# Expert tile steps keyed by tile, free to fall into the next iteration, with new places

### Which function is being tuned?

```python
xz = einsum('bld,ed->ble', layernorm(x), in_proj_w)
x_ssm, z = split(xz, 2)
x_conv = silu(causal_conv(x_ssm, conv_w) + conv_b)
Bm, Cm, dt = split(x_proj(x_conv));  delta = softplus(dt)
# for each token:
h = exp(delta * A) * h + delta * Bm * x_conv
y = einsum('bdn,bn->bd', h, Cm)
# then
x = x + out_proj((y + D_param * x_conv) * silu(z))
t = layernorm(x)
w, idx = top2(softmax(t @ router_w.T + router_b));  w = w / sum(w)
x = x + sum_k(w[k] * (t @ expert_weights[idx[k]]))
```

### What was edited?

Expert steps are keyed by the number of the tile and no longer by iteration and index. For the iterations ahead of the last ones (tables EXPERTS and EXPERTS_LATE) a place of 64 or more now puts the step into the next iteration, at that place less 64, behind the scan steps of that place. Steps of one kind that meet in an iteration from two plans are sorted by tile and by place. All tables of places have new numbers; the expert tables have these:

```diff
     EXPERTS = {
-        "rows_T": [9.55, 12.08, 18.4, 21.22, 28.73, 31.2, 34.29, 40.69, 43.04, 49.92, 53.23, 62.71],
-        "rows_evict": [11.99, 12.7, 20.4, 24.39, 33.08, 34.42, 39.11, 42.23, 46.7, 52.92, 59.05, 65.33],
-        "expert": [12.95, 13.84, 18.76, 27.8, 33.76, 34.9, 40.91, 47.46, 52.88, 56.98, 59.44, 64.58],
-        "expert_evict": [14.9, 16.13, 23.63, 35.21, 37.04, 39.9, 46.28, 54.52, 60.49, 62.6, 66.9, 66.9],
-        "rows_store": [12.13, 17.38, 30, 35.82, 36.27, 45.33, 50.33, 56.59, 61.14, 61.37, 62.31, 65.15],
+        "rows_T": [8.15, 11.01, 18.55, 22.42, 29.03, 32.15, 34.6, 40.69, 43.04, 49.37, 53.58, 63.43],
+        "rows_evict": [10.55, 15.68, 20.94, 24.69, 32.53, 35.17, 38.52, 42.23, 46.19, 53.61, 58.65, 66.9],
+        "expert": [12.67, 15.2, 18.98, 27.8, 33.46, 35.02, 40.91, 47.06, 52.97, 58.29, 61.96, 64.89],
+        "expert_evict": [16.82, 16.97, 23.16, 32.29, 36.62, 38.9, 46.66, 53.52, 58.1, 62.95, 65.9, 68.89],
+        "rows_store": [14.01, 16.99, 32.89, 35.53, 38.08, 45.9, 49.78, 54.44, 59.8, 62.2, 65.43, 70.52],
     }
...
+    def tile_places(j):
+        if j not in EXPERT_PLAN or j > BLOCKS:
+            return []
+        g, lo, count = EXPERT_PLAN[j]
+        table = {BLOCKS - 1: EXPERTS_LATE, BLOCKS: EXPERTS_END}.get(j, EXPERTS)
+        return [(kind if table is EXPERTS else kind.split("_", 1)[1], FIRST_TILE[g] + lo + i, at)
+                for kind, places in table.items() for i, at in enumerate(places) if i < count]
+
     def experts_in(j):
-        if j not in EXPERT_PLAN:
-            return []
-        table = {BLOCKS - 1: EXPERTS_LATE, BLOCKS: EXPERTS_END}.get(j, EXPERTS)
-        return [(at, (kind.split("_", 1)[1] if table is not EXPERTS else kind, i)) for kind, places in table.items()
-                for i, at in enumerate(places) if i < EXPERT_PLAN[j][2]]
+        spots = {}
+        for of in (j - 1, j):
+            for kind, tile, at in tile_places(of):
+                if j == of + (at >= N * C and of < BLOCKS):
+                    spots.setdefault(kind, []).append((at - N * C * (j - of), tile))
+        return [(at, (kind, tile)) for kind, some in spots.items()
+                for at, tile in zip(sorted(at for at, _ in some), sorted(tile for _, tile in some))]
...
+    STEP_IN = {(s[0], s[1]): j for j in ITERATIONS for s in iteration(j) if s[0] in EXPERTS}
 
     def use_of(j, key):
+        j = STEP_IN.get(key, j)
         return USES[j, key]
```

More of the change, by code:

```diff
@@ L50, in mamba_moe_kernel @@
     ITERATIONS = range(-1, BLOCKS + 3)
-    TILE_STEP = {FIRST_TILE[g] + lo + i: (j, i) for j, (g, lo, n) in EXPERT_PLAN.items() for i in range(n)}
+    TILE_PLAN = {FIRST_TILE[g] + lo + i: (j, g, lo + i) for j, (g, lo, n) in EXPERT_PLAN.items() for i in range(n)}
     REGION = E * CAP
@@ L60, in mamba_moe_kernel @@
     COMBINE = {
-        "fetch": [7.35, 22.4, 40.3, 41.68],
-        "gather": [19.21, 20.41, 33.06, 35.43, 48.33, 52.85, 53.39, 61.42],
-        "store": [26.24, 36.34, 57.92, 64.13],
+        "fetch": [4.43, 17.04, 40.17, 40.6],
+        "gather": [11.56, 16.12, 31.02, 32.57, 43.03, 47.9, 48.84, 61.47],
+        "store": [26.67, 34.74, 58.02, 66.48],
     }
     POST = {
-        "load_res": [0, 4.56, 7.16, 13.35],
-        "y_T": [3.95, 4.16, 4.17, 4.17],
-        "y_skip": [5.28, 5.98, 8.38, 9.52],
@@ L69, in mamba_moe_kernel @@
[L69 to L86, removed]
+        "load_res": [0, 0, 4.39, 5.22],
+        "y_T": [4.09, 4.36, 4.77, 4.94],
+        "y_skip": [5.98, 6.88, 6.91, 7.86],
+        "y_gate": [8.01, 9.91, 10.46, 10.62],
+        "out_project": [9.87, 11.97, 14.54, 15.41],
+        "residual": [11.92, 15.14, 15.3, 18.87],
@@ new lines, in mamba_moe_kernel @@
+        "rstd2": [18.78, 23.21],
+        "store_x1": [11.29, 15.99, 17.29, 19.2],
+        "norm2": [18.33, 18.38, 22.18, 23.41],
+        "norm2_T": [17.86, 18.75, 23.8, 25.01],
+        "norm2_evict": [18.84, 21.65, 25.24, 26.15],
+        "router": [18.97, 20.45, 25.26, 26.71],
+        "gate_logits": [20.31, 22.52, 26.95, 28.12],
+        "gate_top": [30.54],
+        "gate_exp": [34.78],
+        "gate_sum": [33.69],
+        "gate_weights": [36.35],
+        "rank": [38.92],
+        "row_of": [40.65],
@@ L87, in mamba_moe_kernel @@
+        "weigh": [44.12, 49.05, 54.1, 61.57],
+        "scatter": [47.13, 51.25, 56.27, 66.9],
     }
     PREP = {
[L89 to L103, removed]
-        "dt_exp": [42.22],
[L105 to L110, removed]
@@ L111, in mamba_moe_kernel @@
-        "b_store": [53.72],
+        "load_x": [1.54, 1.96, 9.28, 11.21],
+        "norm_stat": [5.8, 5.99, 12.7, 14.95],
+        "norm_rstd": [8.51, 17.1],
+        "norm_apply": [10.52, 11.56, 17.95, 18.12],
+        "norm_T": [9.48, 9.92, 15.77, 16.87],
+        "norm_evict": [12.23, 14.15, 18.38, 18.5],
+        "project": [20.97, 22.97, 26.35, 30.55],
+        "z_project": [42.88, 44.17, 50.45, 55.41],
+        "conv_first": [24.51, 28.59, 30.56, 34.07],
+        "conv": [23.38, 24.44, 25.29, 27.86, 28.58, 29.11, 29.66, 30.29, 31.85, 33.3, 34, 34.48],
@@ L112, in mamba_moe_kernel @@
+        "conv_edge": [35.23],
+        "z_evict": [46.63, 48.71, 60.26, 61.66],
+        "silu_x": [37.99],
+        "silu_z": [63.66],
+        "dt_project": [39.25],
+        "dt_exp": [42.22],
+        "xp_project": [36.92],
+        "xp_evict": [39.85],
+        "c_T": [38.8],
+        "c_evict": [40.01],
+        "dt_plus": [42.15],
+        "b_scale": [43.89],
+        "b_store": [51.12],
     }
     EXPERTS = {
-        "rows_T": [9.55, 12.08, 18.4, 21.22, 28.73, 31.2, 34.29, 40.69, 43.04, 49.92, 53.23, 62.71],
@@ L115, in mamba_moe_kernel @@
-        "rows_load": [7.88, 8.35, 12.72, 19.32, 28.81, 32.99, 35.46, 36.93, 46.93, 51.49, 54.6, 55.73],
-        "rows_evict": [11.99, 12.7, 20.4, 24.39, 33.08, 34.42, 39.11, 42.23, 46.7, 52.92, 59.05, 65.33],
-        "expert": [12.95, 13.84, 18.76, 27.8, 33.76, 34.9, 40.91, 47.46, 52.88, 56.98, 59.44, 64.58],
-        "expert_evict": [14.9, 16.13, 23.63, 35.21, 37.04, 39.9, 46.28, 54.52, 60.49, 62.6, 66.9, 66.9],
-        "rows_store": [12.13, 17.38, 30, 35.82, 36.27, 45.33, 50.33, 56.59, 61.14, 61.37, 62.31, 65.15],
+        "rows_T": [8.15, 11.01, 18.55, 22.42, 29.03, 32.15, 34.6, 40.69, 43.04, 49.37, 53.58, 63.43],
@@ new lines, in mamba_moe_kernel @@
+        "rows_load": [4.34, 7.99, 11.71, 17.35, 31.63, 33.07, 35.69, 35.81, 46.96, 50.19, 51.88, 61.59],
+        "rows_evict": [10.55, 15.68, 20.94, 24.69, 32.53, 35.17, 38.52, 42.23, 46.19, 53.61, 58.65, 66.9],
+        "expert": [12.67, 15.2, 18.98, 27.8, 33.46, 35.02, 40.91, 47.06, 52.97, 58.29, 61.96, 64.89],
+        "expert_evict": [16.82, 16.97, 23.16, 32.29, 36.62, 38.9, 46.66, 53.52, 58.1, 62.95, 65.9, 68.89],
+        "rows_store": [14.01, 16.99, 32.89, 35.53, 38.08, 45.9, 49.78, 54.44, 59.8, 62.2, 65.43, 70.52],
@@ L120, in mamba_moe_kernel @@
     }
     EXPERTS_LATE = {
-        "late_rows_load": [4.73, 5.57, 12.47, 12.59, 15.37, 17.1, 18.14, 20.73, 21.08, 28.14, 30.93, 31.68, 32.36, 35.02, 35.83, 42.58, 45.4, 50.78, 51.16, 51.3, 54.72, 54.76, 57.91],
-        "late_rows_T": [8.98, 9.54, 12.36, 13.94, 18.9, 18.91, 22.66, 25.17, 26.35, 28.66, 31.04, 34.03, 34.6, 37.18, 41.88, 45.57, 46.01, 50.51, 53.94, 56.65, 57.83, 59.45, 60.43],
-        "late_rows_evict": [9.11, 12.13, 14.32, 14.77, 19.35, 21.47, 24.76, 26.07, 27.25, 31.93, 34.16, 36.88, 37.89, 40.86, 44.63, 49.2, 49.42, 53.8, 57.01, 59.05, 60.09, 61.04, 66.9],
@@ L125, in mamba_moe_kernel @@
-        "late_expert": [9.75, 11.81, 14.46, 16.22, 20.67, 22.23, 23.51, 27.64, 29.48, 32.04, 35.53, 36.98, 38.99, 40.67, 44.21, 48.12, 49.05, 51.95, 55.77, 59.59, 61.01, 62.96, 66.9],
-        "late_expert_evict": [11.94, 13.44, 18.27, 20.65, 22.9, 24.93, 29.41, 32, 34.09, 35.36, 38.73, 43.11, 44.9, 47.09, 47.8, 52.52, 53.34, 56.21, 60, 62.4, 66.9, 66.9, 66.9],
-        "late_rows_store": [9.8, 14.04, 16.46, 19.23, 28, 29.71, 30.16, 31.57, 33.09, 37.34, 38.19, 45.74, 45.79, 46, 48.78, 51.08, 51.94, 53.87, 57.95, 58.45, 63.07, 63.2, 64.14],
+        "late_rows_load": [4.62, 5.6, 9.37, 9.98, 12.55, 15.04, 18.7, 19.68, 20.33, 28.03, 31.53, 32.28, 32.5, 35.27, 38.68, 44.18, 46.94, 47.9, 52.38, 52.76, 54.42, 56.36, 57.7],
@@ new lines, in mamba_moe_kernel @@
+        "late_rows_T": [7.96, 9.94, 12.28, 12.63, 18.9, 18.91, 21.06, 22.24, 25.53, 27.13, 27.97, 32.73, 34.27, 36.45, 41.88, 45.27, 46.94, 50.51, 53.94, 55.65, 56.83, 58.45, 60.43],
+        "late_rows_evict": [9.11, 12.13, 13.48, 14.43, 19.05, 19.57, 24.74, 26.07, 26.37, 31.93, 33.49, 36.31, 37.21, 40.6, 45.42, 47.95, 50.78, 53.8, 57.01, 60.09, 60.61, 62.68, 66.9],
+        "late_expert": [8.11, 11.24, 13.58, 14.63, 20.67, 22.53, 26.15, 26.42, 29.78, 32.04, 34.78, 36.68, 38.99, 42.03, 45.3, 48.46, 50.44, 52.75, 54.86, 59.59, 61.01, 62.96, 66.9],
@@ L128, in mamba_moe_kernel @@
```

(69 more changed lines are left out.)

### What did one profiled run look like?

One profiled execution on the slowest core, in us unless ns is written; L12 is line 12 of the kernel. 1 busy time (PEld: TensorE's weight loads), 2 busy tenths in 40 slices (PEclk: granted clock), 3 DMA queues, 4 the chain that ended last, 5 costly groups with the idle time before them and its releaser, 6 DMA issues.

```text
span 2879.6 us, 34506 instructions
## 1 busy us (share of the span) xinstructions
PE 2370.9 (82%) x9510; PEld 1385.9 (48%) x9510; DVE 2256.9 (78%) x3144; ACT 1489.0 (52%) x2417; POOL 1811.0 (63%) x1418
## 2 busy tenths in 40 slices
PE   5668777797988989797988989798897979798886
PEld 2335344454545455454545555454555545454433
DVE  3889898898888879898888879898888978877300
ACT  3454555465564646465464656555564646534221
POOL 2455666556565867667675766767686766757532
PEclk8777777798999989898998989899998989899998
DMA  3772421223233434344353433444343334446866
GB/s 126 252 252 90 127 81 47 86 79 116 81 114 100 139 121 111 117 114 136 110 144 102 126 116 114 125 117 148 89 135 121 110 124 115 124 128 179 217 195 160
DMA packets 192570, 366.27 MB, mean 127 GB/s; under 512 B 22912, under 2 KB 22912, under 8 KB 192384
## 3 DMA queue, kind: packets, MB, share of 16 engines
q1 hardware_dynamic: 144272, 263.26, 28.3%
q0 software_dynamic: 28672, 67.13, 10.7%
q10 hardware_dynamic: 19440, 33.69, 3.2%
HBM read 212.73 MB, written 151.26 MB: 126 GB/s over the span
## 4 chain that ended last, share of the span: by engine, by line
PE 39%; DVE 23%; issue 17%; POOL 9%; ACT 9%; DMA 2%; DVEq 0%; SPq 0%; POOLq 0%; ACTq 0%
PE work L1168 27%; DVE h L1002 10%; DVE acc L1010 9%; PE hT L1173 6%; POOL u L717 6%; PE work L1173 3%; ACT decay L863 3%; DVE xc L1033 2%; PE work L1228 2%; ACT L863 1%; POOL x_out L817 1%; ACT xc L915 1%; ACT acc L872 1%; DMA row_scratch<-x_first,row_at 1%; DMA b_ring<-b_scratch 1%
## 5 line engine op out<-in xcount | busy, mean ns | idle before, releaser
L717 POOL TENSOR_TENSOR u<-xc,b_ring 128x1024 f32<-128x1024 f32 x512 | 1228.7, 2404 | 770.5 <-DVE h L1002 587.5
L863 ACT ACTIVATE decay<-dt,neg_a 128x512 f32<-128x512 f32 x1024 | 699.6, 689 | 646.3 <-DVE h L1002 643.2
L1173 PE MATMUL hT<-ident,h 128*128 128x128 f32 x4096 | 697.7, 305 | 392.7 <-DVE acc L1010 316.6
L1173 PEld LDWEIGHTS hT<-ident,h 128*128 128x128 f32 x4096 | 527.0, 156 | 683.6 <-DVE acc L1010 332.2
L1002 DVE TENSOR_TENSOR_SCAN h<-decay,h_last,u 128x512 f32<-128x512 f32 x512 | 651.4, 1274 | 135.1 <-ACT decay L863 70.6
L1002 DVE TENSOR_TENSOR_SCAN h<-decay,u 128x512 f32<-128x512 f32 x512 | 620.1, 1213 | 162.1 <-ACT decay L863 97.4
L1010 DVE SCALAR_TENSOR_TENSOR acc<-hT,ct,acc 128x512 f32<-128x512 f32 x960 | 697.8, 727 | 59.2 <-PE hT L1173 58.6
L1168 PE MATMUL work<-w_exp,xeT 128*128 x1528 | 709.8, 608 | 31.0 <-issue 14.9
L1168 PE MATMUL work<-xnT,w_in 128*128 128x512 f32 x1024 | 486.5, 621 | 0.7 <-issue 0.7
L1168 PEld LDWEIGHTS work<-w_exp,xeT 128*128 128x128 f32 x1528 | 280.5, 193 | 342.9 <-issue 341.8
L1168 PEld LDWEIGHTS work<-xnT,w_in 128*128 128x128 f32 x1024 | 196.2, 202 | 203.8 <-issue 203.8
(11 more groups left out here) (143 smaller groups left out, 1850.0 us busy)
## 6 DMA issues: line engine op xcount, KB each, us to landing
b_ring<-b_scratch SPq DMA_DIRECT2D x256, 256.0 KB, 3.7
xe<-row_scratch SPq DMA_DIRECT2D x165, 256.0 KB
result_scratch<-ye SPq DMA_DIRECT2D x165, 256.0 KB, 3.3
row_scratch<-x_out ACTq DMA_DIRECT2D x32, 1024.0 KB, 4.8
x<-in_x SPq DMA_DIRECT2D x66, 256.0 KB, 5.1
x_scratch<-x SPq DMA_DIRECT2D x64, 256.0 KB, 3.2
xn<-in_x SPq DMA_DIRECT2D x62, 256.0 KB, 4.1
x_out<-x_scratch SPq DMA_DIRECT2D x44, 256.0 KB, 4.3
```

The costliest lines, as they stand in the source:

```text
L717: nc.gpsimd.tensor_tensor(out=u[:, at:at + 2, :], in0=xc[:, half, 2 * k:2 * k + 2, :], in1=b_ring[:, n % ROWS:n % ROWS + 1, :].to_broadcas ...
L863: nc.scalar.activation(decay_bank[g % 2][:], dt[:, half, :], ACT.Exp, scale=neg_a[:, c, n:n + 1]).then_inc(decay_ready, 1)
L1173: last = nc.tensor.transpose(ps[:, k * P:(k + 1) * P], tile(k), ident[:])
```

### What were the times without the change?

| | |
|---|---|
| time, median of 3 | 2886.32 us |
| profiled execution: its own time | 2881.56 us |
| its span | 2879.6 us |
| mean granted TensorE clock | 0.896 of full speed |
| TensorE busy | 2370.9 us, 82% |
| VectorE busy | 2256.9 us, 78% |
| ScalarE busy | 1489.0 us, 52% |
| GpSimd busy | 1811.0 us, 63% |
| chain that ended last: TensorE, VectorE, issue | 39%, 23%, 17% of the span |
| scans (L1002), 1024 of them | 1271.5 us of VectorE |
| h_sum (L1010), 960 on VectorE | 697.8 us |
| expert products and other uses of L1168 with w_exp | 709.8 us of TensorE |

### What did the forecast say?

Mid-run TensorE and VectorE share the bound, but both idle at every second boundary. Closing six gaps saves 31 us, some 2 us a boundary return, leaving 19 us, plus a small clock gain: 2864 us, range 2838 to 2885 us.

### What happened to the run time?

Faster: a run takes 1.7% less time than it did.

The changed kernel takes 2837.98 us (median of 4, 2832.45 to 2843.25), against 2886.43 us before (median of 4): a ratio of 0.983, 95% interval 0.9805 to 0.9855, that is 48 us less.

What follows compares the result with a forecast made beforehand.

Steps and rivals of the forecast that it cites:

- The gap: Six boundaries after odd iterations: VectorE's idle 7.4 us falls to about 2.2, saving 31 us in all; the table load stays.
- What is given back: Moved product of 3.70 us in TensorE's queue among transposes: some 2 us a boundary return as a wait, leaving 19 us.
- The clock and the new places: TensorE may keep its higher pace past the boundary, a small gain; new places elsewhere, a few us either way.
- The strongest way to the other side: Moved product at half clock takes twice 3.70 us, gives back 31 us; places cost 10 more: 2896 us; chance of slower 0.11.
- The rest of the run: New places elsewhere and the run's end, where only TensorE and the transfers matter: a few us either way.

### Why was the prediction right in its direction and too small?

The main cause of the measured 48 us is the carry: the last expert product of an odd iteration, and its eviction, no longer stand ahead of the first decays of the next one, and VectorE's idle time there falls from 7.4 to some 2 us, six times. With the tables of before and the carry alone the kernel took 2859.6 us, 0.9902 of before, so 26 us (medians) to 28 us (ratio) are the carry's by itself. The second cause is that the moved product runs at full clock in the changed kernel (3.70 us at all six boundaries). With the carry alone it took 5.0 to 6.75 us; adding 1.9 us of otherwise useless products to TensorE just ahead of it brought it to 3.70 us and the kernel to 2844.4 us (0.9865), 11 to 15 us less. In the changed kernel it is the new places that bring this; which of them is open.

The rest, some 6 to 10 us, is left to the new places (every table of places has new numbers), and no run takes it apart. In the traces they cost 7 to 8 us up to iteration 4 (692.28 us, against 684.67 with the old tables, the carry and the added products) and gain some 8 us from iteration 15 on (378.2 to 383.7 us in three kernels with the new end tables, 385.8 to 390.7 in five with the old). Without the carry the new places cost time: 2900.6 us, 1.0045 of before. On top of them the carry is worth 63 us.

Point by point:

- *The gap.* The prediction said that six boundaries have 7.4 us of idle VectorE because one expert tile stands ahead of the decays, that the gap falls to about 2.2 us, and that this is worth 31 us. Right: the gaps are 1.6 to 2.3 us after, and 7.4 less that, summed over the six, is 33 us. The table load stayed, 1.28 us before and after; the Trainium skill, in "ScalarE: Activation LUTs", section "What ACT_TABLE_LOAD costs", has about 1283 ns for the load itself, and the trace agrees.
- *What is given back.* This step failed. The prediction took off 2 us a boundary, 12 us in all, for the moved product among transposes that VectorE needs at once. In the changed kernel VectorE waits 0.5 to 0.7 us behind it, 3.4 us over the six. At the boundary ahead of iteration 8 the product ran from 1334.52 to 1338.21 us; VectorE had two sums and two scans to do, from 1334.58 to 1338.21 us, and waited 0.48 us. That work covers nearly all of 3.70 us. It doesn't cover 6.75 us: with the carry alone the wait there is 3.81 us, and 2.0 to 3.8 us at the six boundaries. So 2 us were the low end of what half clock costs, and the changed kernel did not pay it.
- *The clock and the new places.* This step failed too, and by more. In its sum the prediction gave them 3 us together (22 less 19): "a small gain" for the clock, "a few us either way" for the places. Measured, 18 us are left for them: 48 less the 33 of the gaps, and the 3 given back on top. The clock decides between the waits just told, and the run with the added products prices it at 11 to 15 us. Full clock for bare transposes was worth nothing: a product of 3.60 us put into TensorE's idle time of the kernel before left that kernel at 2886.6 us. The trace of before had the sign of the low clock: TensorE idle for 4.59 us, then transposes at 1.12 us, and a granted clock of 0.50 in the first 10 us of the iteration. The Trainium skill, in "TensorE: Matmul & The Clock Gate", section "HAM oscillation — how this bites in real kernels", tells of bursts of products that each begin cold because a wait lies ahead of them. The trace of before agrees, with the 1.12 us; the carry alone shows that shorter waits do it too (a longest idle time of 2.46 us, and then a product of 6.75 us).
- *The even iterations.* The prediction had nothing for them beyond that. Their mean falls from 159.84 to 156.39 us though they take in the moved product, 21 us over the six. With the carry, the added products and the places of before they took 158.77 us, so 1.1 us of the 3.45 come without the new places. The other 2.4 us are in one trace only: with two of the new steps put back the iterations took 158.15 us, and the kernel as a whole 2839.9 us, no different from the changed one. What shows in the waits is that VectorE stands less for GpSimd's u, which the scans read (25.1 us in the stretch from iteration 4 to 15, of which some 12 are in the closed gaps and at the other boundaries; 48.0 before) and more for TensorE's out_project, ahead of the residual sums (39.6 us, and none before). That either sets the time is not shown.
- *The strongest way to the other side* was the moved product at half clock, taking twice its time and giving back all of the 31 us. Half clock came with the carry alone, for part of the product or nearly all of it (5.0 to 6.75 us and not 3.70). But it was overpriced: even there the kernel stayed 26 to 28 us faster than before, since even iterations grew by only 1.4 us each, 8 us in all. It was right in making the moved product's price hang on the clock; the prediction's own sum did not.
- *The rest of the run.* "A few us either way" fits the two ends in size: 1.8 us lost up to iteration 4 in the traces (iterations 1 and 2, which have no expert tiles, are longer by 2.4 and 3.9 us, and the first of the six closed gaps makes up for most of it), 6.0 us won behind the start of iteration 15.

### What carries over to other kernels?

Where one engine's in-order list puts a wait ahead of the work that feeds the busiest engine, as at the end of a loop body, try letting the waiting step fall behind the first steps of the next round: here that was 26 to 28 us of 2886 with the old tables and 63 us with the new ones, which without it were worth less than nothing. So judge new places and such a move together, not one by one. Then look at the granted clock where the moved matmuls land, and at the idle times of TensorE just ahead of them: the same product took 6.75 us behind idle times of 2.46 and 0.54 us, and 3.70 us once a filler stood in the first of them. The filler paid here where a product that VectorE waits for followed; ahead of bare transposes it brought nothing.

### What did the runs show of the hardware that was not expected?

- Adding work made the kernel faster: with the carry and the old tables, 1.9 us of unused products at each of six boundaries took 11 to 15 us off.
- The granted clock fell to half without any long idle time. With the carry alone TensorE idled 2.46 us, ran four transposes in 0.66 us, idled 0.54 us, and its next product of eight matmuls took 6.75 us; the granted clock was 1.00 up to 1334.8 us, while the transposes still ran, and 0.50 from 1335.0 to 1341.7 us. With a group of 1.88 us in that first idle time, of which 0.72 us was left, the product took 3.70 us.
- In the kernel before, a filler of 3.60 us in 4.59 us of idle time kept the next transposes at 0.66 us for some 5 us (1347.9 to 1353 us). TensorE then had three groups of four transposes with 1.1 to 1.2 us of idle time around them, and the next group, at 1353.35 us, took 1.09 us: half clock.
